# First experts placed between attention's batches 3 and 4, their answers gathered during batches 4 to 7, and a shorter norm in the residual stage

### Which function is being tuned?

```python
x = L0_attn_x
xn = _layernorm(x)
x = x + attn(xn, W_qkv, b_qkv) + moe_top3(xn, gW, gb, rW1, rb1, rW2, rb2, sW1, sb1, sW2, sb2)   # the residual x is in both terms
xn = _layernorm(x)
x = x + mamba(xn, norm_w, norm_b, ...) + moe_top1(xn, w_router, gate_up_proj, down_proj, w_gate, w_up, w_down)

def _layernorm(x, eps=1e-05):
    m = mean(x, -1); v = var(x, -1)
    return (x - m) / sqrt(v + eps)

def moe_top3(x, ...):
    topv, topi = top_k(softmax(x @ gW + gb), 3)
    router_out = gelu(x @ rW1[e] + rb1[e]) @ rW2[e] + rb2[e]      # 15 experts, 128 -> 256 -> 128
    return shared(x) + sum over the three of topv * router_out + x

def mamba(x, norm_w, norm_b, ...):
    h = (x - mean(x)) * rsqrt(var(x) + 1e-05) * norm_w + norm_b   # a second norm of the normed x
    xs, res = split(h @ in_proj_w)
    xs = silu(conv4(xs) + conv_b)
    ...
```

### What was edited?

Attention becomes two parts of four batches, with the first experts as a stage between them; each part has its own block and its own PSUM tensors, while the SBUF buffers and the semaphores live through both. Maxima and stacks for batch 4 are still made in batch 3. The loops over batches are written out. In the second part GpSimd issues 24 gathers ahead of each batch's addition, into a buffer `got` that holds all 96 row blocks; in the residual stage no gather is left. `got` shares one SBUF region, `hold`, with the first experts' weights and rows, and with tensors of later stages. The norms of the residual stage take mean and variance by bn_stats and bn_aggr; the second norm's inverse deviation is worked out from the first's variance, both in one power on GpSimd, and both results are written straight from the sum; norm_w and norm_b are applied where ScalarE takes the transposed rows out of PSUM.

Lines that only move or change their indentation are left out.

```diff
-def attention(nc, A, R):
+HALF = B // 2
+def attention(nc, A, R, between):
...
+        def part(lo, hi):
+            own_part = ExitStack()
+            def ps(name, shape):
+                return own_part.enter_context(nc.psum_tensor(f"{name}_{lo}", shape, F32))
...
+            opens, closes = lo == 0, hi == B
+            block = own_part.enter_context(nc.Block())
...
             # sync
-            def batch(b, u, first=False, maxima=True, stacks=True):
+                def batch(b, u):
                     for hf in range(2):
-                    if stacks:
+                        if b + 2 < B:
                             sp.wait_ge(pv_done, b * UNITS + (hf + 1) * (UNITS // 2))
                             load_stacks(sp, R, b + 2, u, hf)
-                    if maxima:
+                        if b + 1 < hi or b + 1 < B and hf == 0:
                             place_max(1 - u, hf, b * 2 + 3 + hf)
...
+                place_max(lo % 2, 1, lo * 2 + 2)
+                for b in range(lo, hi):
+                    batch(b, b % 2)
...
             # gpsimd
-            cuts = [0, NT // 2, 3 * NT // 4, NT]
-            scatter_rows(nc, R, "a", R["aslot"], range(cuts[0], cuts[1]), scattered)
-            for u in range(2):
-                batch(u, u, True)
-                scatter_rows(nc, R, "a", R["aslot"], range(cuts[u + 1], cuts[u + 2]), scattered)
-            with pool.Fori(1, B // 2 - 1) as i:
-                for u in range(2):
-                    batch(i * 2 + u, u, True)
-            for u in range(2):
-                batch(B - 2 + u, u, False)
-            pool.wait_ge(scattered, 16 * R["aslot"].shape[1] * NT)
+                    scatter_rows(nc, R, "a", R["aslot"], range(0, NT // 2), scattered)
+                each = NT // (2 * (hi - lo - 2)) if opens else B // (hi - lo)
+                for b in range(lo, hi):
+                    if not opens:
+                        for n in range((b - lo) * each, (b - lo + 1) * each):
+                            gather_rows(nc, R, "a", R["aslot"], n, R["got"][:, n * T * K:(n + 1) * T * K], gathered, range(T * K))
+                    batch(b, b % 2)
+                    if opens and b < hi - 2:
+                        scatter_rows(nc, R, "a", R["aslot"], range(NT // 2 + b * each, NT // 2 + (b + 1) * each), scattered)
+                if opens:
+                    pool.wait_ge(scattered, 16 * K * NT)
+                else:
+                    pool.wait_ge(gathered, 16 * K * NT)
...
             # tensor; scalar and vector likewise
-            batch(0, 0, 0, True, True)
-            batch(1, 1, 0, False, True)
-            with pe.Fori(1, B // 2 - 1) as i:
-                for u in range(2):
-                    batch(i * 2 + u, u, i, False, True)
-            batch(B - 2, 0, B // 2 - 1, False, True)
-            batch(B - 1, 1, B // 2 - 1, False, False)
-            products(B - 1, 1, UNITS - 1, False)
-            turn_out(B - 1, 3, False)
+                for b in range(lo, hi):
+                    batch(b, b % 2, b // 2, b == 0, b + 1 < B)
+                products(hi - 1, (hi - 1) % 2, UNITS - 1, False)
+                turn_out(hi - 1, 3, False)
...
+            own_part.close()
+        part(0, HALF)
+        between()
+        part(HALF, B)
...
 # norm_and_mix: sync
-            sp.dma_start(nw[:, 0], A["norm_w"].partition_broadcast(P)).then_inc(w_in, 16)
-            sp.dma_start(nw[:, 1], A["norm_b"].partition_broadcast(P)).then_inc(w_in, 16)
+            sp.dma_start(nw[:, 0:1], A["norm_w"].unsqueeze(1)).then_inc(w_in, 16)
+            sp.dma_start(nw[:, 1:2], A["norm_b"].unsqueeze(1)).then_inc(w_in, 16)
...
 # norm_and_mix: gpsimd
-            for b in range(2):
-                gather_rows(nc, R, "a", R["aslot"], b, got[:, b], arrived[b], range(T * K))
-            for b in range(B):
-                u = b % 2
-                def gather(lo, hi):
-                    if b + 2 < B:
-                        gather_rows(nc, R, "a", R["aslot"], b + 2, got[:, u], arrived[u], range(lo, hi))
-                pool.wait_ge(taken, b + 1)
-                gather(0, 3)
-                pool.wait_ge(var_done, b * 2 + 1)
-                nc.gpsimd.tensor_tensor(stat[:, 0, 3], stat[:, 0, 1], minus_half[:], ALU.pow).then_inc(rstd_done, 1)
-                gather(3, 7)
-                pool.wait_ge(var_done, b * 2 + 2)
-                nc.gpsimd.tensor_tensor(stat[:, 1, 3], stat[:, 1, 1], minus_half[:], ALU.pow).then_inc(rstd_done, 1)
-                gather(7, T * K)
+            def inverse_roots(b, u):
+                pool.wait_ge(var_done, b + 1)
+                nc.gpsimd.tensor_tensor(rstd[:, u], spread[:, u], minus_half[:], ALU.pow).then_inc(rstd_done, 1)
+            with pool.Fori(0, B // 2) as i:
+                for u in range(2):
+                    inverse_roots(i * 2 + u, u)
...
 # norm_and_mix: vector, in batch
                 dve.wait_ge(taken, b + 1)
+                for t in range(T):
+                    last = nc.vector.bn_stats(parts[:, t], xs[:, u, t])
+                steps.add(last)
+                steps.settle()
+                if more:
+                    add_experts(*following, 0, steps, first and u == 0)
+                for t in range(T):
+                    last = nc.vector.bn_aggr(moments[:, u, t], parts[:, t])
+                steps.add(last)
+                steps.settle()
+                mean, var = moments[:, u, :, 0], moments[:, u, :, 1]
+                steps.add(nc.vector.tensor_scalar(spread[:, u, 0], var, LN_EPS, None, ALU.add))
+                steps.settle()
+                nc.vector.scalar_tensor_tensor(out=spread[:, u, 1], in0=spread[:, u, 0], scalar=LN_EPS, in1=var,
+                                               op0=ALU.mult, op1=ALU.add).then_inc(var_done, 1)
+                if more:
+                    for k in range(1, K - 1):
+                        add_experts(*following, k, steps)
+                dve.wait_ge(rstd_done, b + 1)
                 if not first:
                     dve.wait_ge(xn_out[u], i * 16)
-                norm_chain(nc, var_done, steps, xs[:, u], xc[:], sq[:], stat[:, 0], xn_t[:, u], xn_done, rstd(1))
+                    dve.wait_ge(x_turned, b - 1)
+                    dve.wait_ge(h_turned, b - 1)
+                for n, dst, done in ((0, xn_t, xn_done), (1, h_t, h_ready)):
+                    for t in range(T):
+                        last = nc.vector.tensor_scalar(dst[:, u, t], xs[:, u, t], mean[:, t:t + 1], rstd[:, u, n, t:t + 1],
+                                                       ALU.subtract, ALU.mult)
+                    last.then_inc(done, 1)
                 if not (first and u == 0):
                     keep_logits(b - 1)
                 dve.wait_ge(xn_done, b + 1)
                 nc.vector.tensor_tensor(R["acc"][:, bass.ds(b * T, T), :], xs[:, u], xn_t[:, u], ALU.add).then_inc(summed, 1)
-                norm_chain(nc, var_done, steps, xn_t[:, u], xc[:], sq[:], stat[:, 1], hn[:], hn_done, rstd(2))
-                dve.wait_ge(hn_done, b + 1)
-                steps.add(nc.vector.tensor_tensor(hn[:], hn[:], nw[:, 0].unsqueeze(1).to_broadcast([P, T, D]), ALU.mult))
-                steps.settle()
-                nc.vector.tensor_tensor(h_t[:, u], hn[:], nw[:, 1].unsqueeze(1).to_broadcast([P, T, D]), ALU.add).then_inc(h_ready, 1)
                 if more:
                     add_experts(*following, K - 1, steps)
...
 # norm_and_mix: scalar
-                nc.scalar.activation(hT_t[:, u, TAPS - 1:], p_T[:, 1], ACT.Copy).then_inc(hT_kept, 1)
+                nc.scalar.activation(hT_t[:, u, TAPS - 1:], p_T[:, 1], ACT.Identity, scale=nw[:, 0:1], bias=nw[:, 1:2]).then_inc(hT_kept, 1)
...
 # two_layers
+        keep(ctx, "hold", [P, max(rows, w1 + w2, NT * D + 2 * E0 * CF0 * P, (NC + 1) * B * L)])
...
-                attention(nc, A, R)
-            expert_tiles(nc, R, "a", tiles0, E0, R["atable"], R["aanswers"], False)
+                attention(nc, A, R, lambda: expert_tiles(nc, R, "a", tiles0, E0, R["atable"], R["aanswers"], False))
```

More of the change, by code:

```diff
@@ L386, in sb @@
             return own.enter_context(nc.sbuf_tensor(name, shape, dt))
-        def ps(name, shape, dt=F32):
-            return own.enter_context(nc.psum_tensor(name, shape, dt))
         def sem(name):
@@ L404, in attention @@
         nmT = sb("nmT", [3 * HH, L], BF16)
[L405 to L409, removed]
         stacked = R["stacked"]
@@ L421, in attention @@
         identb_set, scattered, loaded = sem("identb_set"), sem("scattered"), sem("aloaded")
-        cleared = R["cleared"]
+        cleared, gathered = R["cleared"], sem("gathered")
         UNITS = 4 * T
         SCORES = H * T
[L426 to L439, removed]
-            for u in range(2):
[L441 to L454, removed]
-            def batch(b, u, first=False, maxima=True, stacks=True):
-                for hf in range(2):
-                    if stacks:
-                        sp.wait_ge(pv_done, b * UNITS + (hf + 1) * (UNITS // 2))
```

(215 more changed lines are left out.)

300 lines of the change are left out of this document (238 added, 62 removed).

### Where does the old version spend its time?

The page is one execution under the profiler, slowest core; times in us unless marked ns, Lnnn a source line. Parts: engine busy times, 40 slices in busy tenths (PEclk is TensorE's granted clock), DMA queues, the critical chain, the costliest instruction groups (busy, mean ns, idle before and its releaser), DMA issues. The chain is left out here.

```text
span 1616.0 us, 21961 instructions
## 1 busy us (share of the span) xinstructions
PE 1190.6 (74%) x5892; PEld 591.2 (37%) x5892; DVE 1194.2 (74%) x1908; ACT 839.4 (52%) x1287; POOL 771.6 (48%) x674
## 2 busy tenths in 40 slices
PE   4769778888888739970777768965677676776775
PEld 3435312222222119970444348921232232332332
DVE  7768778888888215534667535568899999999996
ACT  3433067777777738860212213476655555555552
POOL 3221175560000000017884270066889888888884
PEclk9789889999999979995778888988889999999999
DMA  3547024341121014442221512210000000000001
GB/s 112 180 144 237 2 69 122 99 121 45 45 54 35 16 46 113 132 120 61 68 70 63 160 51 78 75 42 26 1 1 0 1 1 1 0 0 1 0 1 52
DMA packets 133749, 98.63 MB, mean 61 GB/s; under 512 B 27247, under 2 KB 119873, under 8 KB 133665
## 3 DMA queue, kind: packets, MB, share of 16 engines
q1 hardware_dynamic: 125473, 80.86, 17.3%
q0 software_dynamic: 8192, 16.79, 3.3%
HBM read 48.89 MB, written 40.24 MB: 55 GB/s over the span
## 5 line engine op out<-in xcount | busy, mean ns | idle before, releaser
L1846 POOL TENSOR_TENSOR y_dbu<-y_du,y_bs 128x512 f32<-128x512 f32 x256 | 321.3, 1280 | 60.1 <-ACT y_bs L1926 59.3
L1981 DVE TENSOR_TENSOR_SCAN y_h<-y_p_da,y_dbu 128x512 f32<-128x512 f32 x256 | 298.9, 1205 | 18.7 <-POOL y_dbu L1846 16.2
L655 ACT ACTIVATE pr<-p_r 128x1024 f32<-128x1024 f32 x256 | 260.2, 1023 | 95.7 <-PE p_r L562 95.2
L1879 PE MATMUL y_p_y<-y_hc,ident_sb 128*128 128x512 f32 x512 | 268.0, 643 | 27.6 <-DVE y_yz L1999 16.2
L678 DVE TENSOR_REDUCE nmax_sb<-p_r 128x2 f32<-128x1024 f32 x224 | 263.2, 1218 | 25.0 <-PE p_r L539 23.0
L1941 ACT ACTIVATE y_p_da<-y_dl,A_neg_sb 128x512 f32<-128x512 f32 x256 | 177.0, 692 | 197.3 <-DVE y_h L1981 197.3
L572 PE MATMUL p_o<-pr,va 128*32 128x512 f32 x1024 | 137.2, 608 | 16.5 <-ACT pr L655 7.9
L1879 PEld LDWEIGHTS y_p_y<-y_hc,ident_sb 128*128 128x128 f32 x512 | 98.7, 202 | 125.8 <-issue 63.6
L492 POOL TENSOR_TENSOR acc_sb<-acc_sb,att 128x512 f32<-128x512 f32 (+1 forms) x8 | 10.2, 1273 | 250.6 <-DMA att<-heads_out 250.6
L1992 DVE TENSOR_TENSOR y_hc<-y_h,y_p_c 128x512 f32<-128x512 f32 x192 | 120.4, 667 | 0.0
L61 POOL DMA_INDIRECT bw_sb<-a_answers,aslot_sb x96 | 101.4, 1057 | 28.2 <-issue 27.6
(11 more groups left out here) (283 smaller groups left out, 2093.4 us busy)
## 6 DMA issues: line engine op xcount, KB each, us to landing
a_table<-zeros_sb SPq DMA_DIRECT2D x1, 7168.0 KB, 32.0
axs<-a_table SPq DMA_DIRECT2D x28, 256.0 KB, 2.9
a_answers<-ay SPq DMA_DIRECT2D x28, 256.0 KB, 2.4
bw_sb<-in_L_ffn_gate_up_proj SPq DMA_DIRECT2D x1, 4096.0 KB, 13.7
q_parts<-qk_p SPq DMA_DIRECT2D x8, 384.0 KB, 2.6
k_parts<-qk_p SPq DMA_DIRECT2D x8, 384.0 KB, 3.3
qs_sb<-q_parts SPq DMA_DIRECT2D x32, 96.0 KB
ks_sb<-k_parts SPq DMA_DIRECT2D x32, 96.0 KB
```

Source lines behind the costliest of these rows:

```text
L655: nc.scalar.activation(pr[:, w % 2, 2 * x:2 * x + 2], p_r[:, bank("st", 2 * w + x)], ACT.Exp).then_inc(exp_done, 1)
L1846: nc.gpsimd.tensor_tensor(dbu[:, n % 2, c], du[:, u, c], bs[:, n % 2], ALU.mult).then_inc(dbu_done, 1)
L1879: nc.tensor.matmul(p_y[:, c], R["ident"][:], hc[:, n % 4, c], start=n == 0, stop=n == NS - 1).then_inc(y_sum, 1)
L1981: nc.vector.tensor_tensor_scan(h[:, n % 4, c], p_da[:, c], dbu[:, n % 2, c], 0.0, ALU.mult, ALU.add).then_inc(h_done, 1)
```

### How fast was the old version?

| what | value |
|---|---|
| time, median of 3 runs | 1618.27 us (1616.08 to 1618.37) |
| the profiled execution's own time | 1617.67 us |
| its span | 1616.0 us |
| TensorE, VectorE, ScalarE, GpSimd busy | 1190.6, 1194.2, 839.4, 771.6 us |
| mean granted TensorE clock | 0.905 of full |

### Faster or slower?

The edit saved 2.7% of the run time.

The kernel takes 1574.28 us after the change (median; 1571.37 to 1575.76) against 1618.26 us before: a ratio of 0.9728, with a 95% interval of 0.9716 to 0.9741. That is 44 us less. The profiled execution took 1571.37 us, its span is 1569.7 us, the mean granted TensorE clock 0.924 (0.905 before).

The account below looks back on a forecast made before the run. GpSimd filled the residual stage before; TensorE would pace it after. Batches save 58 us, the opening wait 9, less 5 for low clock: about 62; minus 25 for the split, net 37, giving 1581 us, range 1565 to 1600.

Parts of the forecast that it names:

- GpSimd paced the stage: Residual stage before the change: GpSimd is the fullest engine, 16.3 of 20 us, nearly all issuing twelve gathers a batch and two powers.
- eight batches at 18.7 us would each give 7.2 us: Residual stage: a batch falls from 18.7 us to about 11.5 us, so eight batches save 58 us.
- The opening wait of 9 us: Start of the residual stage: the 8.8 us wait for the first gather goes, counted as 9 us saved.
- TensorE sets the pace afterwards: Residual stage after the change: twenty passes of 0.43 us, 8.6 us, plus transposes and router make about 11.5 us a batch.
- 5 us on the first batch at the low clock: Residual stage: some 5 us taken off the saving because the first batch runs at the low TensorE clock.
- VectorE's 9 us a batch: Residual stage after the change: twelve expert additions, sixteen short operations, one addition and a few tiny ones, estimated at 9 us.
- the gathers cost nothing under attention: Attention's second part: scatters already ran under attention with VectorE equally busy, so nothing was charged for the moved gathers.
- The price of one more drain and restart: Seams of the split attention: 20 us from attention's end to the experts plus 5 us for refilling and unoverlapped tail, 25 us.

### Why was the prediction right, and where its terms were off?

The forecast was 1581 us, in a range of 1565 to 1600 us, and the kernel took 1574.28 us. The direction and the mechanism held; several terms were mis-sized, and that their sum came close is in part luck. It forecast a gain of 37 us. The two traces differ by 46.3 us: 67.1 us from the residual stage where 62 were forecast, less 26.5 us for the split where 25 were, and 5.6 us more in the program's start and end, where nothing was.

**The main cause: the residual stage lost its gathers, and with them GpSimd as the engine that set its pace.** The stage fell from 170.7 to 103.6 us. Undoing one part at a time shows the shares. With the experts split off as in the change, but gathers and norm as before, the kernel took 1637.68 us; moving the gathers under attention brought it to 1597.05 us (-40.6), and the shorter norm on top to 1574.28 us (-22.8). The shorter norm alone, with the gathers left in place, saved only 15.8 us (1603.12 us): a batch still took some 17 us, and VectorE waited 61.7 us for gathered rows.

**That GpSimd paced the stage: right.** It was read from a window in which GpSimd was 16.3 of 20 us busy and from the 18.7 us between the transposes of two batches. TensorE's waits named VectorE's norm as the releaser, and that was only the last link: with the norm shortened and the gathers left, TensorE still waited for the norm, and VectorE's own wait for gathered rows grew from 29.5 to 61.7 us. The kernel before shows it too, where GpSimd has no more gathers to issue, in its last two batches:

```profile
744.72 0.17 DVE L1361 TENSOR_SCALAR m_stat<-m_stat 128x4 f32<-128x4 f32 x1
...
756.48 0.69 DVE L1363 TENSOR_TENSOR m_xn_t<-m_xc,m_stat 128x512 f32<-128x512 f32 x1 [2.19 <-POOL m_stat L1462]
...
765.52 1.11 PE L1559 MATMUL m_p_T<-ident_sb,m_h_t 128*128 128x128 f32 x4 [7.12 <-DVE m_h_t L1521]
...
858.51 1.12 PE L1559 MATMUL m_p_T<-ident_sb,m_h_t 128*128 128x128 f32 x4 [5.25 <-DVE m_h_t L1521]
...
873.90 0.66 PE L1559 MATMUL m_p_T<-ident_sb,m_h_t 128*128 128x128 f32 x4 [1.06 <-DVE m_h_t L1521]
...
887.30 0.66 PE L1559 MATMUL m_p_T<-ident_sb,m_h_t 128*128 128x128 f32 x4 [2.61 <-DVE m_h_t L1521]
```

The last two batches came 15.4 and 13.4 us after the one ahead of them, with the norm unchanged. The same 13.4 us a batch was measured when only the old norm was put back into the changed kernel.

**That eight batches at 18.7 us would each give 7.2 us: wrong in two places that partly cancel.** Two of the eight never took 18.7 us, as the rows above show. So the seven spaces between the transposes of the eight batches fell from 121.8 to 80.3 us, by 41.5 us. The first batch, for which the sum left 7.2 - 5 = 2.2 us, gave 17.2 us: from its first expert addition to its transposes 27.4 us passed before (738.08 to 765.52) and 10.3 us after (753.43 to 763.72). Before, its variance was ready at 744.9 us, but GpSimd had 27 gathers to issue ahead of the first power, which it began at 755.4 us. The opening wait of 9 us was right: 8.9 us went there.

**That TensorE sets the pace afterwards: right, and slightly mis-sized.** The prediction put 11.5 us on a batch, though its own terms (twenty passes of 0.43 us, and half of 1.1, 1.1 and 1.7 us) add up to 10.6 at most. The trace shows 11.0 us, with TensorE 19.6 of 20 us busy at the 2.4 GHz level: 8.7 us for the passes, as forecast, and 2.4 us for transposes and router. It put 5 us on the first batch at the low clock. TensorE worked without a gap from 763 to 770 us at a granted clock of 0.50, and had 1.00 from 778 us on; the second batch's transposes came 14.3 us after the first's, 3.3 us more than later ones:

```profile
763.72 1.12 PE L1546 MATMUL m_p_T<-ident_sb,m_h_t 128*128 128x128 f32 x4
...
778.00 0.60 PE L1546 MATMUL m_p_T<-ident_sb,m_h_t 128*128 128x128 f32 x4
```

VectorE's 9 us a batch, an estimate, was right: from the second batch to the fourth, not yet held by TensorE, its normed rows start 9.0 and 9.1 us apart. With the old norm it needed 13.4 us and paced the stage itself, so neither half of the change would have reached 11.0 us alone.

**That the gathers cost nothing under attention: right for its pace, wrong at its end.** VectorE was 34.7 of 40 us busy with gathers and without. Attention's second half took 185.2 us with the gathers, and 185.0 us when they were left in the residual stage. The Trainium skill, GPSIMD Engine Reference, section Key points, says that GpSimd shares its SBUF interfaces with VectorE and contends with instructions that read two SBUF inputs or run in a two-port mode; the work that fills VectorE here reads its scores from PSUM, and no contention shows: one maximum took 1.219 us on average in the stretch with the gathers against 1.218 us before. What was missed: the block ended 9.25 us after GpSimd's last operation when the part held gathers, and 1.40 us after it when they were taken out. From attention's last transposes to the folded weights, with which the residual stage begins, that made 23.3 us against 16.7. These 6.5 us belong to the gathers' new place, and the prediction charged nothing for it.

**The price of one more drain and restart: 25 us forecast, 26.5 us in the trace, by parts that were not forecast.** The step took the 20 us from attention's end to the experts as the cost of one more seam, and 5 us for refilling and the unoverlapped tail. The second part was about right: the two halves lose 2.5 us together, and batch 4 starts 3.5 us after the experts' last output. The seams, where one stage ends and the next begins to work, cost 20.2 us, but not as forecast. The drain of batch 3 takes 27.5 us instead of 19.6, as its output waits in line behind loads of stacks for batch 5 and then shares the DMA engines with them (issued 5.5 us after the transposes instead of 1.45, landing after 6.4 us instead of 3.2). The output of batch 7, with no such loads ahead, landed after 3.2 us; no run took the loads away. The Trainium skill, DMA: Bandwidth & Descriptors, section Issuing engines are not separate DMA queues, says that DMAs, whichever engine starts them, run on the same 16 DMA engines and interleave with each other; the doubled landing time agrees. And attention's end stands 23.3 us ahead of the residual stage where the experts' end stood 10.9 us ahead of it. With the gathers left in the residual stage, and 16.7 us in place of 23.3, the seams cost 13.8 us, and the whole split 20.2 us in the trace and 18.8 us in the medians. So the forecast total was close because a drain taken too dear (20 us for 13.8) and a cost left out (6.5 us at GpSimd's end) nearly cancelled.

**What stays open.** The start and the end of the program, which the change hardly touches, were 2.2 and 3.4 us shorter in the profiled execution. At the start this lies within what executions differ by: the changed kernel with the old norm put back is the same program up to the residual stage, and its attention began at 208.9 us where the changed kernel's began at 205.3 and that of before at 207.5. Why the end is shorter is not explained.

### What carries over to other kernels?

When an engine waits for a slow neighbour, look at which engine is fullest in that stretch before shortening the neighbour: here the norm alone gave 15.8 us and most of what it freed turned into a wait for gathers, while moving the gathers to a stage in which their engine was idle gave 40.6 us. After the move, work out the pace of each engine anew, since the norm that was hidden became the limit at 13.4 us a batch, and only both changes reached TensorE's 11.0 us. Here cutting a pipelined stage in two cost its seams (20.2 us with the gathers' end, 13.8 us without) and hardly its pace (2.5 us): look at what is queued ahead of the last output, and at which engine ends last.

### What did the runs show that was not expected?

The end of a block waited for GpSimd some 8 us beyond its last operation where the block had issued 96 indirect DMAs (8.17 us before and after the change, 9.25 us at the new seam), even when the last of those DMAs had been issued long before: at the end of batch 3 it had been issued 59 us ahead of GpSimd's last operation (352.7 to 411.7 us; the scatters run beyond the first two batches). Without indirect DMAs in the block 1.40 us passed. In the second router's block, with 32 scatters, 4.4 us passed after the last of them was issued, its landing included (timeline of the kernel after):

```profile
920.73 0.96 POOL L51 DMA_INDIRECT b_table<-xn_second,bslot_sb  x1 [0.30 <-issue]
926.05 6.90 SPq L1035 DMA_DIRECT2D bxs<-b_table  x5
```

This looks like a cost that grows with the number of indirect DMAs in a block, but no run varied that number alone. Giving the last addition of each half of attention to VectorE, so that GpSimd is done earlier, hid most of it: from that addition the gaps fell to 0.29 and 4.38 us, and the kernel to 1558.61 us. What GpSimd does in that time no record shows.
